# A block with two attention rows and a routed feed-forward layer: capacities of 576 and 512 rows, a merged bias product, later elementwise work

### What does this kernel compute?

```python
h = layernorm(x) * (1 + ca) + sa                   # x: 2 x 1024 x 512
x = x + ga * attn(h)                               # attn(h) = (A * Q) @ W_out + b_out + h
h = layernorm(x) * (1 + cb) + sb
# feed-forward: 2048 tokens, 8 experts of width 352, 2 per token, and a shared expert of width 704
scores = softmax(h @ gate_w);  topk_w, topk_idx = top_k(scores, 2)
routed = sum over a token's 2 experts of topk_w * (silu(h @ w_gate[e]) * (h @ w_up[e])) @ w_down[e]
shared = silu(h @ sw_gate) * (h @ sw_up) @ sw_down
out = x + gb * (routed + shared)
```

### What was edited?

Experts are sorted by their number of rows. The three fullest take the entries 0, 2 and 4 with room for 576 rows, the other five take entries of 512 rows (four tiles, halves of 256 columns). A row past its expert's room goes to an extra pair of entries. The VectorE code that works out entry numbers, ranks and slots gets more steps for this. The bias product of both batch rows becomes one of 8 matmuls, from 24, over columns laid side by side. The matrix of the second batch row is copied out by ScalarE, and multiplied, rounded and split at token tile 6, no longer at tiles 0 and 1. The rests of the shared expert's weights are formed in six pieces at tiles 5, 8, 10, 13, 14 and 15, no longer in four between 163 and 185 us. Sixteen matmuls on the identity, at tile 3, are left out.

```diff
+CAPS, CTS = (CAP, GN), (CT, GT)
+J_OFS = {CT: (0, 1, 2, 4, 3), GT: (0, 1, 2, 3)}
+WIDE = E // 2 - 1
...
+SHARED_LO = {5: 0, 8: 1, 10: 2, 13: 3, 14: 4, 15: 5}
...
+        def tiles_of(par, last):
+
+            return CTS[1] if last and WIDE < E // 2 else CTS[par]
+
+        def half_of(par, last):
+
+            return (CAP if tiles_of(par, last) == CT else GN) // 2
...
                 if t == 2 * GT:
+                    sp.wait_ge(loops_ready, 1)
                     sp.wait_ge(slots_ready, 1)
...
+            def m_block_out(i):
+
+                act.wait_ge(mk_mm, DC * B)
+                nc.scalar.activation(m_rest(i), bank[M_BANKS[1][i]][:, :], ACT.Copy,
+                                     scale=gb_col[:, 0, i:i + 1]).then_inc(m_out, 1)
...
             for k in range(DC):
                 scaled_q_lo(1, k)
-                if k in (1, 2):
-                    shared_in_lo(k - 1)
...
+            def m_block_late(i):
+                dve.wait_ge(m_out, i + 1)
+                dve.tensor_tensor(m_rest(i), m_rest(i), bc_ga[:, 1, :], ALU.mult)\
+                    .then_inc(m32_ready, 1)
...
-                if t < 2:
-                    m_block(1, 2 * t)
-                    m_block(1, 2 * t + 1)
+                if t == NB - 2:
+                    for i in range(DC):
+                        m_block_late(i)
...
-                if t < 2:
-                    m_block_lo(1, 2 * t)
-                    m_block_lo(1, 2 * t + 1)
+                if t == NB - 2:
+                    for i in range(DC):
+                        m_block_lo_late(i)
                 if t in Y_CHUNKS:
                     s_mul_of(0, Y_CHUNKS[t])
+                if t in SHARED_LO:
+                    shared_in_lo(SHARED_LO[t])
...
+                key, rank, lower, place = [order[:, i, :] for i in range(4)]
+                link(dve.scalar_tensor_tensor(key, count, float(E), iota8[:, 0, :], ALU.mult, ALU.subtract))
...
+                link(dve.scalar_tensor_tensor(key, lower, float(CAP - GN), count, ALU.mult, ALU.add))
+                link(dve.tensor_single_scalar(more, key, float(CAP), ALU.is_gt))
+                for r in range(1, ROUNDS):
+                    link(dve.scalar_tensor_tensor(more, key, float(CAP + GN * r), more, ALU.is_gt, ALU.add))
...
+                    for of, to in ((first, ahead), (place, sl), (order[:, 2, :], low)):
...
-            def h_matmul(b):
-                pe.wait_ge(a_ready, b + 1)
+            def h_matmul():
+                pe.wait_ge(a_ready, B + 1)
                 for k in range(DC):
-                    last = product3(bank[H_BANKS[b]][:, :], [qah[:, b, s, k:k + 1].to_broadcast([P, P]) for s in range(2)],
-                                    [wo[:, s, k, :] for s in range(2)], k == 0, k == DC - 1)
+                    columns = bk[:, k * P:(k + 1) * P]
+                    nc.tensor.matmul(bank[H_BANK][:, :], columns, wo[:, 0, k, :], start=k == 0, stop=False)
+                    last = nc.tensor.matmul(bank[H_BANK][:, :], columns, wo[:, 1, k, :], start=False, stop=k == DC - 1)
...
             for t in range(NT):
-                if t == 3:
-                    busy(bank[T2_BANKS[1]], 8)
                 y_matmul(t)
-                if t == 3:
-                    busy(bank[T2_BANKS[1]], 8)
...
             for par in range(2):
-                expert_gate_up(final + par, par, par == 0)
-                expert_down(final + par, par, par == 0)
+                expert_gate_up(final + par, par, True)
+                expert_down(final + par, par, True)
```

More of the change, by code:

```diff
@@ L51 @@
 HOTS = 3
-HALF = CAP // 2
 LO_AT = CAP + CAP % P
@@ L236, in build @@
             held = al("held", [P, E, E])
+            order = al("order", [P, 4, E])
+            low = al("low", [P, 2, NT, 1])
         ewst = sb("ewst", [P, 2, NR * D])
@@ L286, in build @@
         x_in = [sem(f"x_in{j}") for j in range(GT)]
-        sg_in = [sem(f"sg_in{k}") for k in range(DC)]
+        sg_in = [sem(f"sg_in{k}") for k in range(2)]
         sd_in = sem("sd_in")
@@ L533, in _ @@
             final = nc.sync.value_load(loops[0:1, 1:2], min_val=E - 2, max_val=ENTRIES - 2)
-            sp.wait_ge(y_out, 16 * CT * (final + 2))
+            sp.wait_ge(y_out, 8 * sum(CTS) * final + 16 * sum(tiles_of(par, True) for par in range(2)))
             sp.nop(nofuse=True)
@@ L634, in gather @@
                 pool.nop(nofuse=True)
-                for j in range(CT):
+                for j in range(CTS[par]):
                     pool.indirect_dma_start(out=picked[par][:, j, :], out_offset=None, in_=h2_d,
@@ L643, in scatter @@
                 pool.wait_ge(si_ready, u + 1)
-                for place, j in enumerate(J_OF):
-                    pool.wait_ge(y_ready, CT * u + place + 1 + 1)
+                n = tiles_of(par, last)
+                for place, j in enumerate(J_OFS[n]):
+                    pool.wait_ge(y_ready, CT * u + place + counted(place, n) + 1)
                     pool.nop(nofuse=True)
@@ L648, in scatter @@
                                             in_=y[0:CR[j], j, :], in_offset=None, compute_op=ALU.add).then_inc(y_out, 16)
-                if not last:
-                    pool.wait_ge(y_out, 16 * CT * (u + 1))
+                if not (last and par):
+                    pool.wait_ge(y_out, 8 * sum(CTS) * (u - par) + 16 * (n + par * CT))
                     pool.nop(nofuse=True).then_inc(added, 1)
@@ L934, in picked_hi, with select_gb @@
                                              ACT.Copy).then_inc(rt_hi, 1)
-            def select_gb(u, par, place):
-                j = J_OF[place]
+            def select_gb(u, par, last, place):
+                n = tiles_of(par, last)
+                if place >= n:
+                    return
+                j = J_OFS[n][place]
                 if j == 0:
@@ L1019, in pair @@
                         for place in GB_AT[c]:
-                            select_gb(u, par, place)
-                    r_hi_of(u, par, 2 * NR - 1)
+                            select_gb(u, par, last, place)
+                    r_hi_of(u, par, last, 2 * NR - 1)
                     for place in GB_AT[-1]:
-                        select_gb(u, par, place)
-                    if ahead:
+                        select_gb(u, par, last, place)
+                    if ahead and CTS[1 - par] > DC:
                         picked_hi(u + 1, 1 - par, (DC,))
-                    end_copy(u, par)
+                    end_copy(u, par, last)
             with act.Fori(0, more) as i:
@@ L1040, in link, with shared_in_lo @@
                 dve.wait_ge(dve_step, steps[0])
[L1042 to L1046, removed]
+            def shared_in_lo(m):
+                dve.wait_ge(sg_hi, DC)
+                parts = [slice(at + m * P, at + (m + 1) * P) for at in (0, UP_COL)]
+                if m == NS - 1:
+                    parts = [slice(m * P, UP_COL)]
+                for at in parts:
+                    last = dve.tensor_tensor(sgu[:, 1, :, at], sgraw[:, :, at], sgu[:, 0, :, at].bitcast(F32),
+                                             ALU.subtract)
+                last.then_inc(sg_lo, 1)
             def shared_down_lo(half):
@@ L1146, in read_misc @@
                         .then_inc(a_ready, 1)
+                    if b:
+                        dve.wait_ge(a_ready, B)
+                        for i in range(2):
+                            src = qah[:, :, i, :].rearrange("p b k -> p k b").unsqueeze(3).to_broadcast([P, DC, B, Q4])
+                            last = dve.tensor_copy(qas[:, :, i, :, :], src)
+                        last.then_inc(a_ready, 1)
                 else:
@@ L1228, in m_block_lo, with m_block_lo_late, y_bias @@
                     .then_inc(m_lo, 1)
[L1230 to L1237, removed]
+            def m_block_late(i):
+                dve.wait_ge(m_out, i + 1)
+                dve.tensor_tensor(m_rest(i), m_rest(i), bc_ga[:, 1, :], ALU.mult)\
+                    .then_inc(m32_ready, 1)
+            def m_block_lo_late(i):
+                dve.wait_ge(m_hi, DC + i + 1)
+                dve.tensor_tensor(mw[:, 1, 1, i, :], m_rest(i), mw[:, 1, 0, i, :].bitcast(F32), ALU.subtract)\
+                    .then_inc(m_lo, 1)
+            def y_bias():
+                half = B * Q4
+                dve.wait_ge(h_mm, 1)
+                link(dve.tensor_tensor(junk[:, :], bank[H_BANK][:, :], bout[:, :], ALU.add))
+                link(dve.tensor_tensor(junk[0:half, :], junk[0:half, :], bank[H_BANK][half:P, :], ALU.add))
+                for b in range(B):
+                    at = slice(b * Q4, (b + 1) * Q4)
+                    link(dve.tensor_tensor(junk[at, :], junk[at, :], bc_s[at, b, :], ALU.add))
+                    link(dve.tensor_tensor(junk[at, :], junk[at, :], bc_ga[at, b, :], ALU.mult))
             def y_bias_rows():
@@ L1464, in slot_ranks @@
             def slot_ranks():
-                first = extra[:, 3, :]
+                first, place = extra[:, 3, :], order[:, 3, :]
```

(73 more changed lines are left out.)

184 lines of the change are left out of this document (98 added, 86 removed).

### What did one profiled run look like?

How to read it: one execution, slowest core, us unless ns; L and a number is a source line. 1 busy time by engine, 2 the same in 40 slices (tenths; PEclk the granted TensorE clock), 3 DMA queues, 4 the chain that set the end, 5 groups by cost and what they waited for, 6 DMA issues and landing times.

```text
span 701.3 us, 10767 instructions
## 1 busy us (share of the span) xinstructions
PE 674.3 (96%) x3760; PEld 557.2 (79%) x3760; DVE 504.3 (72%) x1097; ACT 276.8 (39%) x535; POOL 175.1 (25%) x221
## 2 busy tenths in 40 slices
PE   7799999999998999999999999998999999999995
PEld 3577677778876887788787888897998989899894
DVE  4887789727897886456767664585968869687853
ACT  3554355435342432412013014263645637454441
POOL 1233133210021210000000023034464644443214
PEclk9999999999999999999999999999999999999999
DMA  8912111013243633331240253465675867666235
GB/s 334 386 33 93 57 65 45 31 42 124 75 154 127 221 108 93 102 106 46 62 142 0 79 159 112 135 200 68 200 117 167 191 107 194 90 196 109 29 41 68
DMA packets 41872, 82.53 MB, mean 118 GB/s; under 512 B 5163, under 2 KB 13373, under 8 KB 41286
## 3 DMA queue, kind: packets, MB, share of 16 engines
q1 hardware_dynamic: 33382, 62.06, 27.0%
q0 software_dynamic: 8448, 19.93, 15.7%
HBM read 59.93 MB, written 23.22 MB: 119 GB/s over the span
## 4 chain that ended last, share of the span: by engine, by line
PE 59%; DVE 9%; issue 2%; DMA 2%; ACT 1%; another core or an unknown queue 0%; POOLq 0%; SPq 0%; POOL 0%; DVEq 0%; ACTq 0%
PE bank L1668 16%; PE bank L1670 16%; PE bank L1669 16%; PE bank L1963 4%; PE bank L1941 2%; DMA sdraw<-in_L_ffn_sw_down 1%; PE bank L1968 1%; DMA ewst<-in_L_ffn_w_up 1%; PE bank L1921 1%; DVE m L1222 1%; DVE rows L1258 1%; DVE st L1060 1%; DVE u L1248 1%; DVE mw L1227 1%; DVE hx L1270 1%
## 5 line engine op out<-in xcount | busy, mean ns | idle before, releaser
L647 POOL DMA_INDIRECT out_rows<-y,si x40 | 61.9, 1548 | 90.8 <-DVE y L1598 83.8
L1668 PE MATMUL bank<-ht,ew 128*128 128x288 f32 x256 | 76.8, 300 | 0.0
L1669 PE MATMUL bank<-ht,ew 128*128 128x288 f32 x256 | 75.6, 295 | 0.0
L1670 PE MATMUL bank<-ht,ew 128*128 128x288 f32 x256 | 75.6, 295 | 0.0
L1668 PE MATMUL bank<-xt,sgu 128*128 128x512 f32 x176 | 70.2, 399 | 4.1 <-DVE xt L1277 2.0
L1670 PE MATMUL bank<-xt,sgu 128*128 128x512 f32 x176 | 69.3, 394 | 0.0
L1669 PE MATMUL bank<-xt,sgu 128*128 128x512 f32 x176 | 69.1, 393 | 0.0
L1668 PE MATMUL bank<-wkv,xt 128*128 128x512 f32 x128 | 54.6, 426 | 0.7 <-DVE xt L1089 0.7
L636 POOL DMA_INDIRECT picked<-h_d,gi x40 | 46.8, 1170 | 24.1 <-issue 9.8
L1669 PE MATMUL bank<-wkv,xt 128*128 128x512 f32 x128 | 51.1, 399 | 0.0
L1670 PE MATMUL bank<-wkv,xt 128*128 128x512 f32 x128 | 51.0, 398 | 0.0
(11 more groups left out here) (343 smaller groups left out, 1695.2 us busy)
## 6 DMA issues: line engine op xcount, KB each, us to landing
xring<-in_L_attn_X SPq DMA_DIRECT2D x32, 256.0 KB, 2.8
ewst<-in_L_ffn_w_gate SPq DMA_DIRECT2D x8, 704.0 KB
ewst<-in_L_ffn_w_up SPq DMA_DIRECT2D x8, 704.0 KB, 5.2
slots<-in_L_wmod SPq DMA_DIRECT2D x4, 1024.0 KB, 7.0
x_d<-rows SPq DMA_DIRECT2D x16, 256.0 KB, 2.0
h_d<-hx SPq DMA_DIRECT2D x16, 256.0 KB, 2.0
xrow<-x_d SPq DMA_DIRECT2D x16, 256.0 KB, 2.7
out_rows<-xrow SPq DMA_DIRECT2D x16, 256.0 KB, 2.1
```

Source lines behind the costliest of these rows:

```text
L647: pool.indirect_dma_start(out=out, out_offset=bass.IndirectOffsetOnAxis(ap=si[0:CR[j], par, j:j + 1], axis=0), in_=y[0:CR[j], j, :], in_of ...
L1668: nc.tensor.matmul(dst, a[0], b[0], start=first, stop=False)
L1669: nc.tensor.matmul(dst, a[0], b[1], start=False, stop=False)
L1670: return nc.tensor.matmul(dst, a[1], b[0], start=False, stop=last)
```

### How long did it take before?

| what | value |
|---|---|
| time, median of 3 | 698.4 us (697.78 to 699.24) |
| profiled execution | 703.05 us, span 701.3 us |
| PE, PEld, DVE, ACT, POOL busy | 674.3, 557.2, 504.3, 276.8, 175.1 us |
| 166 to 172 us: PE, DVE busy | 6.00, 5.91 of 6 |
| 202 to 208 us: PE, DVE busy | 4.91, 5.83 of 6 |
| 230 to 260 us: PE, DVE busy | 30.00, 25.92 of 30 |
| 260 to 280 us: PE, DVE busy | 19.62, 13.72 of 20 |
| 320 to 340 us: PE, DVE busy | 19.02, 15.29 of 20 |
| transposes of gathered rows (timeline, 455.01 us) | eight in 1.03 us |
| indirect gathers, indirect scatters | 40, 40 |

### What did the forecast say?

TensorE was taken to set the pace inside the experts, VectorE the end from about 168 to 215 us. Terms: 19 - 1.5 + 9 - 4 - 2.5 = 20 us, so 678.4 us, stated as 679; range 671 to 689.

### What happened to the run time?

The edit saved 0.76% of the run time.

The changed kernel takes 692.5 us (median of 8 runs, 690.89 to 695.2), the kernel before 697.49 us (8 runs, 696.56 to 699.24). The ratio is 0.9924, with a 95% interval of 0.9905 to 0.9942: faster by some 5 us, where 19 were forecast, and outside the range. The profiled execution took 692.15 us, with a span of 690.4 us. The one profiled before had 703.05 us, 5 us over its own median, so differences of the two traces flatter the change by about 5 us, and the medians decide.

A forecast was written before the change was run, and what follows sets the result against it.

The forecast's parts named there:

- Narrower entries: Inside the experts: 32 columns less per matmul and no fifth tile save 3.8 us for each of five entries, 19 us.
- late weights or rows: Inside the experts: 1.5 us of the saving on the entries is given back to waits for weights or rows.
- Routing steps: In the routing: some 30 small VectorE steps of 0.2 to 0.3 us, where TensorE already waits a little, cost 2.5 us.
- Ahead of the experts: Before the first entry: 9 us gained by 215 us, 4 us lost again, around tiles 6 and 7 above all.
- merged bias product: Just before the first two token tiles: 16 matmuls of 0.23 us fewer on TensorE, 3.7 us.
- moved blocks: At the first two token tiles: moving the blocks of `m` and `mw` off VectorE's chain gives back 5.2 us.
- The blocks of the second batch row at tiles 6 and 7: Between tiles 5 and 15: 5.4 us of blocks come back on VectorE; tiles 6 and 7 lead the 4 us loss.
- The rival, an extra pair of entries: In the experts: fourth fullest expert over 512 rows, an extra pair of 34 + 30 us, about 742 us; slower: 0.08.

### Why was the prediction wrong?

The forecast was 679 us; the changed kernel took 692.5, 5 us below the kernel before. The sign was right and the size was off by a factor of nearly four. **The main cause: the narrower entries earn about 18 us, as forecast, but the routing steps that they need give 7 to 9 of it back, where 2.5 were set aside, and the new place of the shared weights' rests costs 6.6 us, so that the edits ahead of the experts lose about 4 where 5 were to be gained.**

- *Narrower entries, 19 us less 1.5.* Right in mechanism and size. Matmuls of 256 columns start 0.117 us apart, and a narrow entry lasts 27.1 us against 30.3. The forecast had 3.8 us for each of five; the traces have 3.3 to 3.4 for four of them and 4.3 for the last, 17.7 together (one small misreading: the row of eight transposes in 1.03 us makes 0.5 for four, not 0.4). With the capacities and their steps alone the kernel took 688.73 us against 698.11, 9.4 faster; with 7 to 9 us for the steps that makes 16 to 18 for the entries. TensorE now waits 2.9 us in seven places of the experts for the rows `y`, against 1.8 in one place before; 1.5 us were set aside for late weights or rows.
- *Routing steps, 2.5 us.* This term was mis-sized by 5 to 6 us. Small steps repeated in an otherwise unchanged kernel, as many microseconds as the change adds, made it 8.9 us slower (707.47 against 698.54 us, interval 6.6 to 11.4), of which its trace accounts for 8: a wait 5.1 us longer and 2.8 us of slow clock. The forecast had counted thirty steps of 0.2 to 0.3 us, some 7 us, and then priced them at a third, as VectorE seemed to have slack (15.29 us busy of 20). But the slack lies in VectorE's own waits, and the steps stand in its queue ahead of a split of `gtS` that TensorE reaches within 1 us. Of 5.8 us added ahead of that split, 0.54 fell into idle time, and TensorE's wait grew from 1.0 to 6.1 us. After it, the granted clock was 0.52 for 4 us, about the level of 1.2 GHz, and cost 2 us more. With the ranks moved behind that split, and nothing else changed, only 2 us came back (690.5 us, at the edge of the intervals), and TensorE waited for the operands of the slot sums.
- *Ahead of the experts, 9 us gained and 4 lost.* This step failed in its second half. The gain was there, 6.0 us by tile 6 rather than 9: 3.7 stand by tile 0, as forecast for the merged bias product (184.91 to 181.21 us), but only 2.3 more came of the 5.2 of the moved blocks. What was lost was 11 us, from 6.0 ahead to 5.0 behind at tile 15, not 4. The forecast set VectorE's added work against its idle share between 230 and 280 us. What counts is where a piece stands in VectorE's queue: TensorE came to the first chunk of the shared weights at 207.5 us and to the second at 231.2 us, and each piece was formed only behind a whole tile's chain, at 212.2 and 234.7 us. It waited 9.7 us in all for `sgu`, in three waits; the kernel before waited 2.0 us for `xt` where the first of them stands. Behind the first two the clock was at half, 13 and 9 matmuls long. With the rests formed ahead of tile 0 again, and all else as changed, the kernel took 685.9 us, 6.6 faster, with VectorE busy as long as before.
- *The blocks of the second batch row at tiles 6 and 7.* The forecast put most of the loss there. The changed kernel's trace shows none: VectorE does them from 215.0 to 221.3 us, while TensorE is in the first chunk, and then VectorE itself stands idle for 1.7 us. But the wait for the rests may hide them: of the two kernels with early rests, one waited 1.5 us for these blocks and the other not at all. Together with the merged bias product and the identity matmuls left out they may be worth 2.8 us (688.73 us for the capacities alone, 685.9 for everything with the rests early); the intervals overlap, so this isn't settled. Sixteen identity matmuls put back brought nothing (693.92 us).
- *The rival, an extra pair of entries at 742 us.* It didn't occur: 35 scatters, five each for three entries and four each for five. Its price was too high, too: the row of 34 us held more than one entry, as an entry lasts 30.3 us, so a wide and a narrow one more would be about 57 us (an estimate), not 64.

The sum by medians is -9.4 for the capacities with their steps, +6.6 for the place of the rests and -2.8 for the other edits, -5.6 us. It proves nothing, as it only chains the differences from the kernel before to the changed one; it misses the measured -5.0 by what the kernel before differs between two sets of runs (698.11 and 697.49 us). Two errors of the same kind make the miss: 5 to 6 us of the routing term, and 9 us of the term ahead of the experts, forecast as 5 gained and measured as 3.8 lost.

The steps of 8, 128 and 512 columns took 0.17, 0.29 and 0.69 us on VectorE in this trace: sixteen times fewer columns take over half the time, and short steps are not cheap. The Trainium skill, "VectorE: DVE Perf Modes", section "The TRN2 errata — SBUF-src ops pay a fixed extra latency per instruction", gives (N+151)/0.96 ns for an fp32 addition of N columns, measured there at 512 and 2048 columns. Worked out from it, estimates for 8, 128 and 512 columns are 0.166, 0.291 and 0.691 us, and this trace agrees.

### What carries over to other kernels?

Work added to an engine that is idle a quarter of the time is not free where it stands ahead of something that the bound engine will soon ask of it: take the first instruction of the bound engine that waits on that queue, read how long it waits now, and charge every added microsecond ahead of it in full, less the queue's own idle time up to there. For split operands, compare when each piece is formed with when its user reaches it; a count of free time per stage doesn't show it. How early is early enough was not measured here: only the place ahead of tile 0 was tried. And a wait of several microseconds on TensorE is to be charged with the slow clock that follows.

### What did the runs show of the hardware?

The granted clock fell behind waits of 3.5, 4.8 and 6.1 us to half, and stayed there while TensorE was already fully busy. Over the kernels 8 to 14 matmuls of 512 columns behind such a wait started 0.43 us apart and not 0.23, which cost 2 to 3 us on top; behind a wait of 1.4 us for `sgu` all were 0.23 apart. Between two starts of 512 columns lay 0.43 us in such a stretch (timeline after):

```profile
213.20 0.63 PE L1757 MATMUL bank<-xt,sgu 128*128 128x512 f32 x1
213.63 0.63 PE L1755 MATMUL bank<-xt,sgu 128*128 128x512 f32 x1
214.06 0.63 PE L1756 MATMUL bank<-xt,sgu 128*128 128x512 f32 x1
```

At the full clock, products of 512 columns inside an entry of the kernel before start 0.23 us apart (469.20 and 469.43 us). The Trainium skill, "TensorE: Matmul & The Clock Gate", section "Wait — 56ns, not 53.3ns?", gives 426.7 ns for 512 columns at the lower clock, with which this trace agrees, and 215.7 ns at the full one, where this kernel's matmuls are 8% further apart.

A wait of the same length need not bring the same clock. Behind the 2.0 us wait for `xt` at tile 6 the granted clock was 0.84 and then 0.73 in the execution profiled before (windows from 214 and from 218 us), and 1.00 from 200 to 220 us, with the same code there and the same wait, in the kernel with the capacities alone. So single traces of the same code differ by a microsecond or two in such a stretch: tile 15 ends its matmuls at 272.08 us in one and at 270.60 in the other. With the 3 us in the first entry of the execution profiled before (a 1.8 us wait for `y` and the slow clock behind it) this is about the whole of the 5 us that it lies over its median.
